# Contraction passes over 64 rows in place of zero-padded passes over 128, in a transformer block with a rotation (TensorE row counts)

## Chip, cores and metric

The kernel runs on one core of a Trainium2 chip. The metric is device time in microseconds (us) of one execution; lower is better.

## The reference, cut to what matters

Two layers follow one another on x of shape (8, 512, 576), with one condition vector of 576 numbers for each of the 8 batches. All of it is float32.

```python
# layer 0, a transformer block whose scales, shifts and gates come from the condition
ada = silu(c) @ W_ada + b_ada
shift_msa, scale_msa, gate_msa, shift_mlp, scale_mlp, gate_mlp = split(ada, 6)
h = layernorm(x) * (1 + scale_msa) + shift_msa
x = x + gate_msa * (attention(h, W_qkv, b_qkv, 16 heads of 36) @ W_proj + b_proj)
h = layernorm(x) * (1 + scale_mlp) + shift_mlp
x = x + gate_mlp * (gelu(h @ W_fc1 + b_fc1) @ W_fc2 + b_fc2)      # 576 -> 2304 -> 576
# layer 1, a rotation in a 64-dimensional subspace
U = qr(P).Q                                                        # (576, 64)
R = expm(A(c))                                                     # (8, 64, 64), A skew
z = x @ U
x = x + (z @ R - z) @ U.T
```

## The kernel before, in words

The width is 576 = 4 x 128 + 64, so each product over it is made of four full tiles of 128 rows and one remainder of `REM` = 64 rows (`KT` = 4, `PAR` = 128).

For accuracy each float32 operand of the large products is split in a high part (rounded to `fp32r`) and a low part (the rest), and a product is the sum high x high + high x low + low x high. `PASSES` lists these matmuls: three for each of the four full tiles, and two for the remainder. The first of those two has 128 rows, since the high and low halves of the remainder's weights are stacked in one tile. The second (weights tile 2*KT, activation tile 2*KT+1) has only 64 rows of data. `FULL_PASSES` is the same list with 128 rows in every entry, so here the last pass reads 64 more rows, which are zeros in the activation (`hT`, `h2T`), or ones and zeros in `aT` and `wlast` (below). A product is 14 matmuls in both lists. All 14 accumulate in one PSUM bank.

The program has four stages, each a block with a barrier behind it:

1. Setup (to about 72 us): the condition's product `ada`, the splitting of the attention's weights, and the projection's effective bias `beff`. True float32 products here (L385, L401) use row counts of 128 and 64, one after the other; each is two TensorE instructions.
2. Attention (about 72 to 1540 us): 8 batches, each of 64 slots (16 heads x 4). In every slot TensorE does the scores for a row maximum (L975, 108 rows), the scores for the exponential (L991, 109 rows) and the two products with the values (L1002, L1003). Between them, by the table `FIRST_SLOT`, it does the `units`: `v` (8 tiles per batch, L909, 128x288), `qk` (9 tiles per batch, L921, 128x512), `p` (projection, 8 tiles per batch, L954, 128x288), transposes `ln` and `tr`, and `el`, one step of an elimination (L963) that GpSimd (POOL) carries out for the QR. A unit's 14 matmuls are done in two halves of 7, in one slot or in two adjacent ones. TensorE issues all of this strictly in the order of the table; an `el` waits until POOL has masked a row (L529), and POOL gets to that after `divide` (L621), which waits for VectorE (DVE) to read a head's output.
3. Rotation (about 1545 to 1732 us): small products of 64 rows.
4. MLP (about 1732 us to the end): 16 chunks of 256 tokens, each of 18 steps (`FT`). A step is `fc1` (14 matmuls of 128x256, L1618) for the next tile of 128 hidden units and `fc2` (12 matmuls of 128x288, L1631) for this one. At eight of the 18 steps an extra stands between them: transposes `ln` and `t`, the product `z` with the rotation (L1665, true float32) and `o` (L1672). SP, ScalarE and DVE have queues of their own and follow by semaphores.

The bias of the projection is put into the last pass's spare rows: the spare rows of `aT` are 1.0, and `wlast` holds the remainder's weights in rows 0 to 63, the bias's high part in row 64 and its low part in row 96. The spare rows and columns of `hT`, `h2T`, `x2T`, `ecur`, `xs`, `UT` and `xa` are filled once; those of the MLP by six memsets of DVE (L1516 to L1521), for which SP and TensorE wait on the semaphore `padded` before they begin.

```python
PASSES += [(2 * KT, 2 * KT, PAR), (2 * KT, 2 * KT + 1, REM)]
FULL_PASSES = [(_w, _a, PAR) for _w, _a, _ in PASSES]
```

Of the kernel before, what the change touches and what calls it, by code (L numbers as in the profile page):

```python
# [10 lines left out]
RANK = 64  # L11
# [25 lines left out]
FULL_PASSES = [(_w, _a, PAR) for _w, _a, _ in PASSES]  # L37
# [115 lines left out]
def build(nc, x, cond_t, w_ada, b_ada, w_qk, b_qk, w_v, b_v, w_proj, b_proj, w_fc1, b_fc1, w_fc2,  # L153
# [18 lines left out]
    with every:  # L172
# [19 lines left out]
        wlast_done = sem("wlast_done")  # L192
# [8 lines left out]
        wlast = sb(attn, "wlast", [PAR, C], fp32r)  # L201
# [58 lines left out]
        with nc.Block() as block:  # L260
# [44 lines left out]
            @block.scalar  # L305
            def _(act):
                act.wait_ge(cond_in, 16)
                act.activation(siluT[:, :, :], cond[:, :, :], ACT.Silu).then_inc(silu_done, 1)
                for i, (src, dst, n, t) in enumerate(STAGES):
                    rows = PAR if t < KT else REM  # L310
                    act.wait_ge(stage_in[i % 3], 16 * (i // 3 + 1))
                    act.activation(dst[0:rows, t if t < KT else 2 * KT, :], stage[i % 3][0:rows, 0:n], ACT.Copy).then_inc(hi_done, 1)
                act.wait_ge(hi_done, len(STAGES))
                act.activation(wlast[0:REM, :], f32(wp[0:REM, 2 * KT, :]), ACT.Copy).then_inc(wlast_done, 1)

            @block.vector
            def _(dve):
                dve.wait_ge(silu_done, 1)
                dve.memset(siluT[REM:REM + 1, KT, :], 1.0).then_inc(silu_done, 1)
                dve.wait_ge(bvec_in, 48)  # L320
                dve.memset(bvb[:, :, :], 1.0).then_inc(bvb_done, 1)
                dve.wait_ge(bvb_done, 1)
                for t in range(KT + 1):
                    dve.tensor_scalar(bvb[:, t, :], bvb[:, t, :], bv[:, t:t + 1], None, ALU.mult).then_inc(bvb_done, 1)

                dve.wait_ge(g_mm, 1)
                dve.wait_ge(const_ready, 6)
                dve.tensor_copy(chol[:, 0:RANK], PB[5][0:RANK, 0:RANK]).then_inc(chol_init, 1)
# [12 lines left out]

                dve.wait_ge(bada_in, 16)
                for i, (c0, n) in enumerate(ADA_CHUNKS):
                    dve.wait_ge(ada_mm, i + 1)
                    dve.tensor_tensor(ada[:, c0:c0 + n], PB[i % 2][0:BATCH, 0:n], bada[:, c0:c0 + n], ALU.add).then_inc(ada_rows, 1)
                    split_lo(2 * i)
                    split_lo(2 * i + 1)
                    if i == 0:
                        for tt in range(TT):
                            normalise(dve, 0, tt)  # L350
                dve.wait_ge(adaT_mm, 1)
                for j in range(4):

                    for rows, f0, f1 in ((PAR, 0, KT), (REM, KT, KT + 1)):
                        dve.tensor_scalar(adaT[0:rows, j, f0:f1, :],
                                          PB[4][0:rows, 40 * j + 8 * f0:40 * j + 8 * f1].rearrange("p (f b) -> p f b", b=BATCH),
                                          float(j % 2), None, ALU.add).then_inc(adaT_done, 1)
                for i in range(2 * len(ADA_CHUNKS), len(STAGES)):
                    split_lo(i)
                dve.wait_ge(beff_step, KT + 1)  # L360
                for half in range(2):
                    dve.tensor_tensor(beff[:, half * HALF:(half + 1) * HALF], PB[2 + half][:, 0:HALF],
                                      bproj[:, half * HALF:(half + 1) * HALF], ALU.add).then_inc(beff_done, 1)
                dve.memset(f32(wlast[REM:PAR, :]), 0.0).then_inc(beff_done, 1)
                dve.wait_ge(beff_done, 3)
                dve.tensor_copy(bhi[:, :], beff[:, :]).then_inc(beff_done, 1)
                dve.tensor_copy(wlast[REM:REM + 1, :], beff[REM:REM + 1, :]).then_inc(beff_done, 1)
                dve.wait_ge(beff_done, 4)
                dve.tensor_tensor(wlast[96:97, :], beff[96:97, :], f32(bhi[96:97, :]), ALU.subtract).then_inc(beff_done, 1)
# [56 lines left out]
        xo = [sb(acts, f"xo{i}", [PAR, C]) for i in range(2)]  # L426

# [13 lines left out]
        CONSTANTS = RING + 6  # L441
# [44 lines left out]
        with nc.Block() as block:  # L486
# [278 lines left out]
            def _(dve):  # L765
# [3 lines left out]
                dve.memset(f32(hT[REM:PAR, A_PARTS - 1, :]), 0.0).then_inc(fixed, 1)  # L769
                dve.memset(f32(aT[REM:PAR, A_PARTS - 1, :]), 1.0).then_inc(fixed, 1)  # L770
# [112 lines left out]
            def _(pe):  # L883
# [20 lines left out]
                def v_tile(it, half, tt, part):  # L904
# [3 lines left out]
                    for (w, a, rows), first, last in halves(part, FULL_PASSES):  # L908
# [5 lines left out]
                def qk_tile(it, t, part):  # L914
# [5 lines left out]
                    for (w, a, rows), first, last in halves(part, FULL_PASSES):  # L920
# [22 lines left out]
                def project(it, qt, half, part):  # L943
# [8 lines left out]
                    for (w, a, rows), first, last in halves(part, FULL_PASSES):  # L952
                        weights = wlast[:, cols] if last else wp[0:rows, w, cols]
                        mm = pe.matmul(bank, aT[0:rows, a, :], weights, start=first, stop=last)  # L954
# [100 lines left out]
        UT = sb(every, "UT", [PAR, C])  # L1055
# [3 lines left out]
        xa_wide = sb(every, "xa", [PAR, (KT + 1) * PAR])  # L1059
        xa = xa_wide[:, 0:C]  # L1060
# [87 lines left out]
        with nc.Block() as block:  # L1148
# [32 lines left out]
            def _(pool):  # L1181
# [5 lines left out]
                pool.memset(xa_wide[:, C:(KT + 1) * PAR], 0.0).then_inc(fixed2, 1)  # L1187
                pool.wait_ge(fixed2, 2)
# [20 lines left out]
            def _(dve):  # L1209
# [16 lines left out]
                for half in range(2):  # L1226
                    dve.tensor_scalar(UT[0:RANK, half * HALF:(half + 1) * HALF], PB[3 + half][0:RANK, 0:HALF], su[:, 0:1], None, ALU.mult).then_inc(ut_done, 1)
# [75 lines left out]
            def _(pe):  # L1303
# [45 lines left out]
                for f in range(KT + 1):  # L1349
# [3 lines left out]
                    pe.matmul(PB[2 + f % 2][0:rows, :], UT[0:RANK, f * PAR:f * PAR + rows], flat(R), start=True, stop=True).then_inc(e_mm, 1)  # L1353
# [5 lines left out]
        xs_wide = sb(mlp, "xs", [PAR, CT, (KT + 1) * PAR])  # L1359
        xs = xs_wide[:, :, 0:C]  # L1360
# [4 lines left out]
        dzT = sb(mlp, "dzT", [PAR, PAR])  # L1365
        ecur = sb(mlp, "ecur", [PAR, KT + 2, RANK])
# [33 lines left out]
        padded = sem("padded")  # L1400
        PADS = 6
# [14 lines left out]
        with nc.Block() as block:  # L1416
            @block.sync
            def _(sp):
                sp.wait_ge(padded, PADS)

# [93 lines left out]
            def _(dve):  # L1514
                dve.sem_inc(k_free, 2)
                dve.memset(f32(h2T[0][REM:PAR, A_PARTS - 1, :]), 0.0).then_inc(padded, 1)  # L1516
                dve.memset(f32(h2T[1][REM:PAR, A_PARTS - 1, :]), 0.0).then_inc(padded, 1)
                dve.memset(x2T[REM:PAR, KT, :], 0.0).then_inc(padded, 1)
                dve.memset(ecur[:, KT:KT + 2, :], 0.0).then_inc(padded, 1)
                dve.memset(xs_wide[:, :, C:(KT + 1) * PAR], 0.0).then_inc(padded, 1)  # L1520
                dve.memset(UT[RANK:PAR, :], 0.0).then_inc(padded, 1)  # L1521
                dve.wait_ge(padded, PADS)

# [38 lines left out]
                def take(it, unit):  # L1562
# [10 lines left out]
                    elif kind == "z":  # L1573
                        dve.tensor_copy(dzT[:, :], G[pos % 2][:, 0:PAR]).then_inc(k_free, 1)
# [36 lines left out]
            def _(pe):  # L1611
                pe.wait_ge(padded, PADS)

                def fc1(m, ft, h):
                    if not isinstance(m, int) or m >= 2:
                        pe.wait_ge(g_lo, m - 1)
                    for i, (w, a, rows) in enumerate(FULL_PASSES):
                        mm = pe.matmul(F[ft % 2][:, 0:CH], w1[0:rows, w, ft * PAR:(ft + 1) * PAR], h[0:rows, a, :],  # L1618
                                       start=(i == 0), stop=(i == len(FULL_PASSES) - 1))
# [15 lines left out]
                def extra(b, j, unit):  # L1635
# [4 lines left out]
                    if kind in ("ln", "t"):  # L1640
                        if kind == "ln":
                            pe.wait_ge(ln2, (n + 1) * CT + tt + 1)
                            src = xa_wide[:, :]
                        else:
                            pe.wait_ge(x2_done, 2 * CT * (n - 1) + 2 * tt + 2)
                            src = xs_wide[:, tt, :]
# [7 lines left out]
                        pe.transpose(there[:, 0:PAR], src[:, KT * PAR:(KT + 1) * PAR], ident[:, :]).then_inc(k_full, 1)  # L1654
                    elif kind == "z":
# [4 lines left out]
                        wide = ecur[:, :, :].rearrange("p f e -> p (f e)")  # L1660
                        for f in range(KT + 1):
                            if f == KT:
                                pe.wait_ge(k_free, use + 2)
                                alone(pe)
                            mm = pe.matmul(here[:, 0:PAR], wide[:, f * RANK:f * RANK + PAR], x2T[:, f, :], start=(f == 0), stop=(f == KT))  # L1665
# [88 lines left out]
```

## Time and profile before

| What | Value |
|---|---|
| Median of 3 runs | 2816.71 us (2814.69 to 2818.42) |
| The profiled execution: its own time | 2816.71 us |
| The profiled execution: its span | 2815.0 us |
| Mean granted TensorE clock over the span | 0.926 |
| Busy: TensorE matmul (PE) | 2443.0 us, 87% of the span, 15225 matmuls |
| Busy: TensorE weight load (PEld) | 2071.6 us, 74% |
| Busy: DVE | 1450.4 us, 52% |
| Busy: ScalarE (ACT) | 1080.2 us, 38% |
| Busy: GpSimd (POOL) | 930.6 us, 33% |
| Mean DMA rate | 57 GB/s |

The span runs from the first to the last profiled instruction; the execution's own time is 1.7 us longer. A matmul's end is modelled, so its duration holds the time until its result is out, and matmuls in a row overlap: what one costs in a stream is the distance from its start to the next one's start. A granted clock of 1.00 is TensorE's upper level (2.4 GHz), and 0.5 the lower (1.2 GHz).

### The profile page before, as it was taken

To read this page: it belongs to the slowest core of one execution; us is meant where nothing else is said; L and a number is where in the kernel's file an instruction comes from. 1 tells how busy PE (TensorE), PEld (TensorE's weight loads), DVE (VectorE), ACT (ScalarE), POOL (GpSimd) and SP (SyncE) were. 2 spreads that over 40 slices of the span, in tenths; PEclk is the share of its full clock that TensorE was granted. 3 is DMA by queue.
4 is the path that set the end of the run, shared out by engine and by line. 5 is a ranking of instruction groups with operands and counts; after the bars stand their busy time and mean duration, and the time that the engine had idled before them with its cause. 6 is when DMAs were issued, how large, how long until landed. Compare 5 with 4: busy or idle time off the path is not lost. (4 is left out here: it accounts for less than half of the span.)

```text
span 2815.0 us, 49871 instructions
## 1 busy us (share of the span) xinstructions
PE 2443.0 (87%) x15225; PEld 2071.6 (74%) x15225; DVE 1450.4 (52%) x2967; ACT 1080.2 (38%) x2298; POOL 930.6 (33%) x1979
## 2 busy tenths in 40 slices
PE   6687979889798797897986657999999999999998
PEld 1566757667576575675754256999999999999998
DVE  3577776767767667667763264233223323333332
ACT  2265555555555455555552120222222222222221
POOL 1054544545545454454554370111111111111110
PEclk9798989989999898998997755999999999999999
DMA  6122121221212212222111631010111011101100
GB/s 216 34 72 60 56 83 46 74 61 56 83 46 73 59 51 63 61 73 61 55 50 39 199 97 44 10 37 27 46 35 41 26 37 31 37 26 37 32 28 26
DMA packets 90996, 160.95 MB, mean 57 GB/s; under 512 B 23488, under 2 KB 34960, under 8 KB 90704
## 3 DMA queue, kind: packets, MB, share of 16 engines
q1 hardware_dynamic: 77840, 110.61, 13.8%
q0 software_dynamic: 11856, 46.60, 5.0%
q8 instruction: 148, 2.42, 0.4%
q14 instruction: 128, 1.05, 0.1%
q10 hardware_dynamic: 1024, 0.26, 0.0%
HBM read 80.23 MB, written 20.30 MB: 36 GB/s over the span
## 5 line engine op out<-in xcount | busy, mean ns | idle before, releaser
L1618 PE MATMUL bank<-h2T,w 128*128 128x256 f32 x4032 | 531.3, 283 | 10.4 <-issue 7.6
L1618 PEld LDWEIGHTS bank<-h2T,w 128*128 128x128 f32 x4032 | 508.2, 191 | 12.0 <-issue 8.8
L1529 DVE TENSOR_TENSOR glo<-bank,ghi 128x256 fp32r<-128x256 f32 x288 | 122.2, 424 | 714.7 <-ACT bank L1499 714.7
L1631 PE MATMUL bank<-w,ghi 128*128 128x288 f32 x2304 | 482.8, 301 | 0.4
L709 ACT ACTIVATE phi<-bank 128x512 fp32r<-128x512 f32 x512 | 303.1, 592 | 306.4 <-PE bank L1003 280.0
L1498 ACT ACTIVATE ghi<-bank,b 128x256 fp32r<-128x256 f32 x288 | 136.9, 475 | 729.1 <-PE bank L1618 729.0
L838 DVE TENSOR_TENSOR plo<-pf,phi 128x512 fp32r<-128x512 f32 x512 | 365.4, 714 | 88.2 <-ACT pf L712 82.5
L831 DVE TENSOR_REDUCE negm<-bank 128x1 f32<-128x512 f32 x512 | 349.1, 682 | 103.9 <-PE bank L975 87.9
L1631 PEld LDWEIGHTS bank<-w,ghi 128*128 128x128 f32 x2304 | 369.4, 189 | 5.7 <-DVE x2T L1539 2.1
L1631 PE MATMUL bank<-w,glo 128*128 128x288 f32 x1152 | 341.2, 296 | 0.0
L712 ACT ACTIVATE pf<-bank 128x512 f32<-128x512 f32 x512 | 303.1, 592 | 0.0
L921 PE MATMUL bank<-hT,wqk 128*128 128x512 f32 x1008 | 259.6, 397 | 2.9 <-DVE hT L790 2.9
L1002 PE MATMUL bank<-phi,vv 128*73 128x512 f32 x512 | 237.5, 464 | 27.5 <-DVE plo L838 23.5
L975 PE MATMUL bank<-ks,qs 108*128 108x512 f32 x512 | 237.2, 464 | 20.7 <-issue 15.8
L991 PE MATMUL bank<-qs,ks 109*128 109x512 f32 x512 | 223.7, 437 | 11.6 <-ACT pf L712 10.9
L921 PEld LDWEIGHTS bank<-hT,wqk 128*128 128x128 f32 x1008 | 191.1, 190 | 47.1 <-DVE hT L790 3.3
L1631 PEld LDWEIGHTS bank<-w,glo 128*128 128x128 f32 x1152 | 216.3, 188 | 0.0
L1003 PE MATMUL bank<-plo,vv 128*73 128x512 f32 x512 | 214.9, 420 | 0.0
L963 PE MATMUL bank<-masked,ones 128*128 128x192 f32 x256 | 72.2, 366 | 112.8 <-issue 108.2
L1472 POOL TENSOR_TENSOR xs<-xs,x2T 128x288 f32<-128x288 f32 x64 | 49.5, 806 | 361.9 <-DVE x2T L1539 361.9
L909 PEld LDWEIGHTS bank<-wv,hT 128*128 128x128 f32 x896 | 139.5, 203 | 25.9 <-DVE qklo L802 16.4
L909 PE MATMUL bank<-wv,hT 128*128 128x288 f32 x896 | 150.8, 314 | 7.8 <-DVE qklo L802 7.8
(217 smaller groups left out, 3560.0 us busy)
## 6 DMA issues: line engine op xcount, KB each, us to landing
xln<-x POOLq DMA_DIRECT2D x16, 1152.0 KB, 6.4
qs<-qkhi SPq DMA_DIRECT2D x192, 72.0 KB
ks<-qkhi SPq DMA_DIRECT2D x192, 72.0 KB
wst<-w_fc POOLq DMA_DIRECT2D x34, 288.0 KB, 3.1
x_d<-xln POOLq DMA_DIRECT2D x32, 288.0 KB, 2.5
xa<-x_d SPq DMA_DIRECT2D x32, 288.0 KB, 2.8
xs<-x_d SPq DMA_DIRECT2D x16, 576.0 KB, 3.8
out<-xs SPq DMA_DIRECT2D x16, 576.0 KB, 2.9
```

The lines of the kernel that those rows point to most:

```text
L709: act.activation(phi[n % 2][:, :], S[n % 2][:, :], ACT.Exp, scale=SCALE).then_inc(exp_hi, 1)
L712: act.activation(pf[n % 2][:, :], S[n % 2][:, :], ACT.Exp, scale=SCALE).then_inc(exp_f, 1)
L831: dve.tensor_reduce(negm[m // TT % 2][:, m % TT:m % TT + 1], M[m % 2][:, :], AX.X, ALU.max, negate=True).then_inc(m_read, 1)
L838: dve.tensor_tensor(plo[n % 2][:, :], pf[n % 2][:, :], f32(phi[n % 2][:, :]), ALU.subtract).then_inc(p_lo, 1)
L909: mm = pe.matmul(G[g_bank(it, u)][:, 0:HALF], hT[0:rows, a, tt * PAR:(tt + 1) * PAR], wv[0:rows, w, half * HALF:(half + 1) * HALF], start= ...
L921: mm = pe.matmul(G[g_bank(it, u)][:, :], wqk[0:rows, w, t * PAR:(t + 1) * PAR], hT[0:rows, a, :], start=first, stop=last)
L975: pe.matmul(M[m % 2][:, :], qs[h % RING][0:STACK, qt * PAR:(qt + 1) * PAR], ks[h % RING][0:STACK, :], start=True, stop=True).then_inc(m_fu ...
L991: pe.matmul(S[m % 2][:, :], ks[h % RING][:, kt * PAR:(kt + 1) * PAR], qs[h % RING][:, :], start=True, stop=True).then_inc(s_full, 1)
L1002: pe.matmul(O[0:2 * HD + 1, :], v, phi[n % 2][:, :], start=(kt == 0), stop=False)
L1003: pe.matmul(O[0:2 * HD + 1, :], v, plo[n % 2][:, :], start=False, stop=(kt == TT - 1)).then_inc(pv, 1)
L1618: mm = pe.matmul(F[ft % 2][:, 0:CH], w1[0:rows, w, ft * PAR:(ft + 1) * PAR], h[0:rows, a, :], start=(i == 0), stop=(i == len(FULL_PASSES) ...
L1631: mm = pe.matmul(Y[2 * tt + half][:, 0:HALF], g[ft % 2][:, span], w2[:, ft, w, half * HALF:(half + 1) * HALF], start=(ft == 0 and i == 0), ...
```

## The change

`FULL_PASSES` goes, and `v`, `qk`, `p` and `fc1` use `PASSES`, so that the last of the 14 matmuls of each has 64 rows. The projection's bias no longer rides in spare rows: a matmul of its own, of 33 rows (`ones33` times `bias2`, with the bias's high part in row 0 and its low part in row 32), opens each projection tile. The last transposes of `ln` and `t` in the MLP write 64 columns in place of 128, `z` uses 64 columns of `ecur` instead of 128 and 64 rows in its last tile, and `o` has 64 rows. The fills of spare rows go, with the semaphore `padded`, as does one copy of ScalarE for `wlast`.

The first pair of lines with `halves` below stands in `v_tile`, and `qk_tile` is changed in the same way.

```diff
-FULL_PASSES = [(_w, _a, PAR) for _w, _a, _ in PASSES]
...
-                act.wait_ge(hi_done, len(STAGES))
-                act.activation(wlast[0:REM, :], f32(wp[0:REM, 2 * KT, :]), ACT.Copy).then_inc(wlast_done, 1)
...
-                dve.memset(f32(wlast[REM:PAR, :]), 0.0).then_inc(beff_done, 1)
+                dve.memset(f32(bias2[:, :]), 0.0).then_inc(beff_done, 1)
                 dve.wait_ge(beff_done, 3)
                 dve.tensor_copy(bhi[:, :], beff[:, :]).then_inc(beff_done, 1)
-                dve.tensor_copy(wlast[REM:REM + 1, :], beff[REM:REM + 1, :]).then_inc(beff_done, 1)
+                dve.tensor_copy(bias2[0:1, :], beff[0:1, :]).then_inc(beff_done, 1)
                 dve.wait_ge(beff_done, 4)
-                dve.tensor_tensor(wlast[96:97, :], beff[96:97, :], f32(bhi[96:97, :]), ALU.subtract).then_inc(beff_done, 1)
+                dve.tensor_tensor(bias2[32:33, :], beff[32:33, :], f32(bhi[32:33, :]), ALU.subtract).then_inc(beff_done, 1)
...
-                dve.memset(f32(hT[REM:PAR, A_PARTS - 1, :]), 0.0).then_inc(fixed, 1)
-                dve.memset(f32(aT[REM:PAR, A_PARTS - 1, :]), 1.0).then_inc(fixed, 1)
+                dve.memset(f32(ones33[:, :]), 1.0).then_inc(fixed, 1)
...
-                    for (w, a, rows), first, last in halves(part, FULL_PASSES):
+                    for (w, a, rows), first, last in halves(part, PASSES):
...
-                    for (w, a, rows), first, last in halves(part, FULL_PASSES):
-                        weights = wlast[:, cols] if last else wp[0:rows, w, cols]
-                        mm = pe.matmul(bank, aT[0:rows, a, :], weights, start=first, stop=last)
+                        pe.matmul(bank, ones33[:, :], bias2[:, cols], start=True, stop=False)
+                    for (w, a, rows), _, last in halves(part, PASSES):
+                        mm = pe.matmul(bank, aT[0:rows, a, :], wp[0:rows, w, cols], start=False, stop=last)
...
-                sp.wait_ge(padded, PADS)
...
-                dve.memset(f32(h2T[0][REM:PAR, A_PARTS - 1, :]), 0.0).then_inc(padded, 1)
-                dve.memset(f32(h2T[1][REM:PAR, A_PARTS - 1, :]), 0.0).then_inc(padded, 1)
-                dve.memset(x2T[REM:PAR, KT, :], 0.0).then_inc(padded, 1)
-                dve.memset(ecur[:, KT:KT + 2, :], 0.0).then_inc(padded, 1)
-                dve.memset(xs_wide[:, :, C:(KT + 1) * PAR], 0.0).then_inc(padded, 1)
-                dve.memset(UT[RANK:PAR, :], 0.0).then_inc(padded, 1)
-                dve.wait_ge(padded, PADS)
...
-                pe.wait_ge(padded, PADS)
...
-                    for i, (w, a, rows) in enumerate(FULL_PASSES):
+                    for i, (w, a, rows) in enumerate(PASSES):
                         mm = pe.matmul(F[ft % 2][:, 0:CH], w1[0:rows, w, ft * PAR:(ft + 1) * PAR], h[0:rows, a, :],
-                                       start=(i == 0), stop=(i == len(FULL_PASSES) - 1))
+                                       start=(i == 0), stop=(i == len(PASSES) - 1))
...
-                        pe.transpose(there[:, 0:PAR], src[:, KT * PAR:(KT + 1) * PAR], ident[:, :]).then_inc(k_full, 1)
+                        pe.transpose(there[0:REM, 0:PAR], src[:, KT * PAR:C], ident[:, :]).then_inc(k_full, 1)
...
-                            mm = pe.matmul(here[:, 0:PAR], wide[:, f * RANK:f * RANK + PAR], x2T[:, f, :], start=(f == 0), stop=(f == KT))
+                            mm = pe.matmul(here[0:RANK, 0:PAR], ecur[0:rows, f, :], x2T[0:rows, f, :], start=(f == 0), stop=(f == KT))
```

## Rows read from the trace of the kernel before

**Rows 1.** Windows: busy time of each engine, granted clock (PEclk), DMA share, GB/s.

```profile
82.00:1540.00 1458.00, 1224.90 (x6059) 933.53 (x6058) 1004.40 (x1864) 771.67 (x1569) 709.39 (x1699) 0.92 0.21 60
1740.00:2815.00 1075.00, 1053.12 (x8251) 1040.57 (x8251) 322.24 (x852) 267.02 (x670) 130.63 (x166) 0.99 0.11 33
42.50:67.50 25.00, 20.88 (x74) 7.07 (x73) 8.54 (x19) 5.88 (x9) 3.24 (x6) 1.00 0.55 167
```

**Rows 2.** Chain that ended last, in an MLP step: start, us, instructions merged.

```profile
1846.73 0.44 PE bank L1650 x4
...
1847.28 1.60 PE bank L1631 x12
1848.88 1.69 PE bank L1618 x14
```

**Rows 3.** Timeline, TensorE, setup, L385: start, duration, rows*columns of weights.

```profile
43.09 0.59 PE L385 MATMUL bank<-wada,siluT 128*8 128x512 f32 x1
43.62 0.59 PE L385 MATMUL bank<-wada,siluT 64*8 64x512 f32 x1
44.05 0.59 PE L385 MATMUL bank<-wada,siluT 64*8 64x512 f32 x1
44.57 0.60 PE L385 MATMUL bank<-wada,siluT 128*8 128x512 f32 x1
```

**Rows 4.** Timeline, TensorE, setup, L401, whose weights have 128 columns.

```profile
66.19 0.41 PE L401 MATMUL bank<-stage,bvb 128*128 128x288 f32 x1
66.43 0.41 PE L401 MATMUL bank<-stage,bvb 128*128 128x288 f32 x1
66.77 0.51 PE L401 MATMUL bank<-stage,bvb 64*128 64x288 f32 x1
67.11 0.40 PE L401 MATMUL bank<-stage,bvb 64*128 64x288 f32 x1
```

**Rows 5.** Timeline, TensorE, rotation, L1316, from 128 to 65 rows.

```profile
1604.82 0.38 PE L1316 MATMUL bank<-scratch,siluT 128*8 128x256 f32 x1
1605.04 0.38 PE L1316 MATMUL bank<-scratch,siluT 65*8 65x256 f32 x1
```

**Rows 6.** Timeline, TensorE, starts after idle time and what follows (bracket: idle before, releaser).

```profile
757.94 0.46 PE L1002 MATMUL bank<-phi,vv 128*73 128x512 f32 x1 [0.42 <-DVE plo L838]
758.24 0.39 PE L1003 MATMUL bank<-plo,vv 128*73 128x512 f32 x1
758.47 0.39 PE L975 MATMUL bank<-ks,qs 108*128 108x512 f32 x1
...
2140.66 0.38 PE L1618 MATMUL bank<-h2T,w 128*128 128x256 f32 x1 [1.47 <-issue]
2140.88 0.40 PE L1618 MATMUL bank<-h2T,w 128*128 128x256 f32 x2
...
573.87 0.30 PE L901 MATMUL bank<-ident,xln 128*128 128x128 f32 x1 [1.25 <-DVE hT L790]
574.01 0.38 PE L901 MATMUL bank<-ident,xln 128*128 128x128 f32 x2
```

**Rows 7.** Lines by form, TensorE: count | busy, mean ns | idle before, releasers.

```profile
L1618 PE MATMUL bank<-h2T,w 128*128 128x256 f32 x4032 | 531.3, 283 | 10.4 <-issue 7.6 <-DVE h2T L1560 2.8
L921 PE MATMUL bank<-hT,wqk 128*128 128x512 f32 x1008 | 259.6, 397 | 2.9 <-DVE hT L790 2.9
```

**Rows 8.** Timeline, POOL and then TensorE, one elimination step of the sixth batch.

```profile
1036.74 0.43 POOL L621 TENSOR_TENSOR early<-oraw,recip 128x144 f32<-128x144 f32 x1 [4.77 <-DVE oraw L849]
...
1046.27 0.40 PE L963 MATMUL bank<-masked,ones 128*128 128x192 f32 x1 [2.47 <-POOL masked L529]
```

**Rows 9.** Waits of TensorE: us in total, times, longest.

```profile
PE bank L963 <- issue: 108.2, 32, 6.7
```

**Rows 10.** Timeline, DVE, and chain, the start of the MLP block.

```profile
1732.49 0.27 DVE L1516 MEMSET h2T<- 64x256 f32 x1 [3.23 <-PEq L1148]
...
1734.43 1.08 PE bank L1650 x4
```

More of the change, by code:

```diff
@@ L191, in build @@
         hi_done, lo_done, beff_step = sem("hi_done"), sem("lo_done"), sem("beff_step")
-        wlast_done = sem("wlast_done")
         bvec_in, bvb_done, beff_done = sem("bvec_in"), sem("bvb_done"), sem("beff_done")
@@ L200, in build @@
         wp = sb(attn, "wp", [PAR, W_PARTS, C], fp32r)
-        wlast = sb(attn, "wlast", [PAR, C], fp32r)
+        bias2 = sb(attn, "bias2", [33, C], fp32r)
         bqk = sb(attn, "bqk", [PAR, QK_TILES])
@@ L426, in build @@
         xo = [sb(acts, f"xo{i}", [PAR, C]) for i in range(2)]
+        ones33 = sb(acts, "ones33", [33, PAR], fp32r)
         masked_row = sb(acts, "masked", [PAR, 3 * RANK])
@@ L440, in build @@
         X, XM, XA = PB[7][:, 0:TT * OW], PB[7][0:TT, 0:PAR], PB[7][:, :].rearrange("p (f t) -> p f t", t=PAR)
-        CONSTANTS = RING + 6
+        CONSTANTS = RING + 5
         modulated, hT_hi = sem("modulated"), sem("hT_hi")
@@ L919, in qk_tile @@
                         pe.wait_ge(g_free, g_use(it, u) + 1)
-                    for (w, a, rows), first, last in halves(part, FULL_PASSES):
+                    for (w, a, rows), first, last in halves(part, PASSES):
                         mm = pe.matmul(G[g_bank(it, u)][:, :], wqk[0:rows, w, t * PAR:(t + 1) * PAR], hT[0:rows, a, :],
@@ L951, in project @@
                             pe.wait_ge(g_free, g_use(it, ("tr", qt)) + 3)
-                    for (w, a, rows), first, last in halves(part, FULL_PASSES):
-                        weights = wlast[:, cols] if last else wp[0:rows, w, cols]
-                        mm = pe.matmul(bank, aT[0:rows, a, :], weights, start=first, stop=last)
+                        pe.matmul(bank, ones33[:, :], bias2[:, cols], start=True, stop=False)
+                    for (w, a, rows), _, last in halves(part, PASSES):
+                        mm = pe.matmul(bank, aT[0:rows, a, :], wp[0:rows, w, cols], start=False, stop=last)
                     if part == 1:
@@ L1054, in build @@
         b1 = sb(every, "b1", [PAR, FT])
-        UT = sb(every, "UT", [PAR, C])
+        UT = sb(every, "UT", [RANK, C])
         CH = 2 * PAR
@@ L1058, in build @@
         CHUNKS = BATCH * NC
-        xa_wide = sb(every, "xa", [PAR, (KT + 1) * PAR])
-        xa = xa_wide[:, 0:C]
+        xa = sb(every, "xa", [PAR, C])
         stats2 = sb(every, "stats2", [PAR, 2, 6])
@@ L1186, in _ @@
                 pool.memset(mhalf2[:, :], -0.5).then_inc(fixed2, 1)
-                pool.memset(xa_wide[:, C:(KT + 1) * PAR], 0.0).then_inc(fixed2, 1)
-                pool.wait_ge(fixed2, 2)
+                pool.wait_ge(fixed2, 1)
                 chunk_invert(pool, 0, 0)
@@ L1226, in _ @@
                 for half in range(2):
-                    dve.tensor_scalar(UT[0:RANK, half * HALF:(half + 1) * HALF], PB[3 + half][0:RANK, 0:HALF], su[:, 0:1], None, ALU.mult).then_inc(ut_done, 1)
+                    dve.tensor_scalar(UT[:, half * HALF:(half + 1) * HALF], PB[3 + half][0:RANK, 0:HALF], su[:, 0:1], None, ALU.mult).then_inc(ut_done, 1)
                 for v in range(NV):
@@ L1352, in _ @@
                         pe.wait_ge(e_done, f - 1)
-                    pe.matmul(PB[2 + f % 2][0:rows, :], UT[0:RANK, f * PAR:f * PAR + rows], flat(R), start=True, stop=True).then_inc(e_mm, 1)
+                    pe.matmul(PB[2 + f % 2][0:rows, :], UT[:, f * PAR:f * PAR + rows], flat(R), start=True, stop=True).then_inc(e_mm, 1)
         rot.close()
@@ L1358, in build @@
         every.enter_context(mlp)
-        xs_wide = sb(mlp, "xs", [PAR, CT, (KT + 1) * PAR])
-        xs = xs_wide[:, :, 0:C]
+        xs = sb(mlp, "xs", [PAR, CT, C])
         h2T = [sb(mlp, f"h2T{i}", [PAR, A_PARTS, CH], fp32r) for i in range(2)]
@@ L1364, in build @@
         x2T = sb(mlp, "x2T", [PAR, KT + 1, PAR])
-        dzT = sb(mlp, "dzT", [PAR, PAR])
-        ecur = sb(mlp, "ecur", [PAR, KT + 2, RANK])
+        dzT = sb(mlp, "dzT", [RANK, PAR])
+        ecur = sb(mlp, "ecur", [PAR, KT + 1, RANK])
         gate2 = sb(mlp, "gate2", [PAR, C])
@@ L1399, in build @@
         gate2_in, e_in, gb2_done, xs_biased, x2_done, out_done = (sem(n) for n in ("gate2_in", "e_in", "gb2_done", "xs_biased", "x2_done", "out_done"))
-        padded = sem("padded")
-        PADS = 6
         outc = out.rearrange("b (t p) c -> b p t c", p=PAR)
@@ L1573, in take @@
                     elif kind == "z":
-                        dve.tensor_copy(dzT[:, :], G[pos % 2][:, 0:PAR]).then_inc(k_free, 1)
+                        dve.tensor_copy(dzT[:, :], G[pos % 2][0:RANK, 0:PAR]).then_inc(k_free, 1)
                     else:
@@ L1642, in extra @@
                             pe.wait_ge(ln2, (n + 1) * CT + tt + 1)
-                            src = xa_wide[:, :]
+                            src = xa[:, :]
                         else:
                             pe.wait_ge(x2_done, 2 * CT * (n - 1) + 2 * tt + 2)
-                            src = xs_wide[:, tt, :]
+                            src = xs[:, tt, :]
                         pe.wait_ge(k_free, use + 1)
@@ L1659, in extra @@
                         alone(pe)
-                        wide = ecur[:, :, :].rearrange("p f e -> p (f e)")
                         for f in range(KT + 1):
+                            rows = PAR if f < KT else REM
                             if f == KT:
```

## Prediction, made before the changed kernel was run

> **What bounds the kernel now.** I read the windows first, to see which stage is held by which engine. In the MLP's 1075 us TensorE is busy for 1053 at a clock of 0.99, the other engines for less than a third [rows 1]: it is TensorE-bound almost without a gap. In the attention's 1458 us it is busy for 1225, so there is slack somewhere. Then I read the chain through an MLP step: 14 matmuls of fc1 in 1.69 us (0.12 each) and 12 of fc2 in 1.60 us (0.133 each), back to back [rows 2]. 18 x 16 such steps of 3.29 us are 947 us of the stage. Whatever is added between two matmuls there comes out at the end in full. The waits show that the attention's slack sits in front of L963, the elimination's broadcast: 108 us in 32 waits [rows 9]. Last I looked in the timeline for places where TensorE already passes between 64 and 128 rows, since that is what the change brings into every product.
>
> **What a change of row count costs.** In the setup's L385 (weights of 8 columns, 512 moving columns) two matmuls of 64 rows start 0.43 us apart, but the step from 128 to 64 rows takes 0.53 and the one from 64 to 128 rows 0.52 [rows 3]: 0.09 us more each way. In L401 (weights of 128 columns) matmuls start 0.24 apart. From the last of 128 rows to the first of 64 it is 0.34, and from there to the next, which has 64 rows too, 0.34 again [rows 4]. The first excess is the wait before the new weights may be loaded, the second the load itself, which elsewhere hides under the matmul before and here lies open. Together 0.20 us for one switch. Both are at the full clock [rows 1], so they hold as they stand for the stages in question. That a load of 128 columns lies open for 0.10 us is also seen with the fp32r operands of fc1: after idle time the second matmul starts 0.22 after the first [rows 6] where 0.12 is usual. With 73 columns (L1002) it is 0.30 for 0.23, or 0.07. With an identity (L901) it is 0.14 for 0.11, or 0.03 [rows 6, 2]. I take **0.198 us** (0.093 + 0.105) into a pass with 128 columns of weights, 0.16 into L1002 and 0.12 into a transpose.
>
> The step from 128 to 65 rows (L1316) takes 0.22, as do 256 columns at L385's rate of 512 in 0.43 [rows 5, 3], and 108 follows 128 in 0.23 as one L1003 follows another 512-column pass [rows 6]. So it isn't any difference in rows that costs; the boundary lies between 64 and 65, and 33 rows and 64 rows are on its other side.
>
> The Trainium skill has the reason in TensorEngine Tiling (Array Packing), Key Properties: changing the tiling mode, not just the tile, drains the engine. [...] The row has 0.09 for this part, and I go by the row.
>
> **MLP.** Each of the 288 fc1 tiles (4032 matmuls by 14 [rows 7]) goes into its 64-row pass and out again: 288 x 2 x 0.198 = 114.0 us. 64 of the ways out lead into a transpose and cost 0.08 less: -4.9. Each of the 32 `z` gets a 64-row last tile, two more switches: 32 x 2 x 0.198 = 12.7. `o` has 64 rows, follows fc1's 64-row pass and goes to fc2, so it adds no switch of its own. The narrower outputs (64 columns) change nothing: the moving columns stay the same. The six memsets in front of the block go: TensorE started 1.9 us after the first of them [rows 10]: -1.9. Sum: **+119.9**.
>
> **Attention.** The 136 units of `v` and `qk` (1008/14 = 72 `qk` [rows 7], and 64 `v`, 8 a batch) have one 64-row pass each, whose way out is into L1002: 136 x (0.198 + 0.16) = 48.7. The 64 `p` tiles have that too, and ahead of it the new 33-row matmul: 0.133 for itself (288 columns, as in fc2 [rows 2]) and two switches: 64 x (0.358 + 0.133 + 0.396) = 56.8. Together 105.5 if all of it is on the path. Part of it is not. POOL's work for an elimination step starts when DVE has read a head's output, and in the stretch shown it ends 9.5 us later with TensorE waiting for its last 2.5 us [rows 8]. Switches in that stretch eat this wait and cost nothing. By the slot table, such waits (slots 21, 33, 40, 49, and 57 in some batches) have about 5.5 unit ends in their stretches per batch: 5.5 x 8 x 0.358 = 16 us are hidden. If this cover is worth nothing, the 16 us are back. The rest of the waits [rows 9] lies where no unit stands. DVE and ScalarE are later by what TensorE is later and have room. Leaving out ScalarE's copy to `wlast` and the fills of `hT` and `aT` is worth under 1 us, which I put at -0.5. Sum: **+89**.
>
> **Total.** 119.9 + 89 = +209 us. The profiled execution's own time, 2816.7, is also the median, 1.7 above its span. So 2816.7 + 209 = **3026 us**, +7.4%.
>
> **Bounds.** There are 576 + 64 = 640 switches in the MLP, 272 + 256 = 528 in the attention. If the load of the new weights stays hidden and only the 0.093 is paid, this is 1168 x 0.093 = 108.6, plus 8.5 for the bias matmuls, less 8 hidden and 2.4 saved: +107, or 2923. If every switch costs 0.198 and nothing is hidden: 231.3 + 8.5 - 2.4 = +237, or 3054. The narrow outputs of `z` (64 columns at 128 rows) appear in no float32 product of the trace that stands between wider ones. If they count as a switch as well, 32 x 2 x 0.198 = 12.7 more. If they could gain anything, it would be half of a weight load that is hidden anyway, nothing.
>
> **Rivals.**
> - *Only the wait, not the load (8%).* For it: an instruction's weights might be fetched while the old ones drain. Against it: rows 4 show the second 0.10. 2923 us.
> - *Fewer rows cost nothing here (6%).* All switches that the trace shows are in true float32 products of two instructions; the passes of fc1, `v`, `qk` and `p` are fp32r with one, and none of these has 64 rows before. If they switch freely, what is left is the bias matmuls (+8.5, some of it hidden) against 2.4 saved: 2816.7 + 6 - 2 = 2821 us, not measurably slower. It decides as soon as a switch costs less than about 5 ns (5.6 us over 1168). Against it: the load lies open in fp32r after idle time just as in float32 [rows 6, 4], so the mechanism is common. The Trainium skill puts it this way in TensorE: Matmul & The Clock Gate, Why this matters for your kernels: a single matmul of 32 rows takes the time of one of 128. The trace agrees for the matmul itself: 512 columns take 0.43 with 64 rows and 256 columns 0.22 with 128 [rows 3, 5]. The way into and out of it is what costs.
> - *The granted clock falls too (10%).* The gaps bring TensorE's streaming share in the MLP from nearly all to about 3.29 of 3.69 us. At the lower level four transposes take 1.08 us instead of 0.44 [rows 10, 2], so work there takes at least twice as long. If a twentieth of the stage's 1195 us fell to it, that would be some 60 us more: 3086 us. Against it: the clock in the attention is 0.92 with TensorE busy for 84% and long waits in it [rows 1], and the added gaps are of 0.2 us.
> - *As forecast (73%).* The other 3% go to something that makes it faster.
>
> **Numbers.** A difference of 0.2% (5.6 us) is what a measurement here can tell. The range is 2923 to 3085: from the first rival's price to the forecast's upper end with `z`'s switches (3067) and a small share of the clock's case. It leaves out the case of free passes and the worse part of the clock's. Faster 0.03, same 0.04, slower 0.93.
>
> **What the profile after would show.** In the MLP the start after a last fc1 pass (now 64*128) should come 0.10 late and the one behind it again, and the same at the way out: a step of 3.69 us instead of 3.29. TensorE's matmul count rises by 64. PEld loses its overlap at each switch. The waits at L963 shrink by some 15 us. The clock stays at 0.99 in the MLP. The prediction is wrong if fc1's 14 passes plus fc2's 12 still take 3.3 us, if the excess is near 0.2 instead of 0.4 a step, or if the attention grows by much less than the MLP does, which would mean that slack covers more than POOL's waits.

## The result and the profile after

| | Before | After |
|---|---|---|
| Median of the timed runs | 2817.06 us (2814.69 to 2818.42, 4 runs) | 2993.02 us (2987.70 to 2996.78, 4 runs) |
| The profiled execution: own time, span | 2816.7, 2815.0 us | 2989.7, 2987.6 us |
| Mean granted TensorE clock over the span | 0.926 | 0.926 |

The changed kernel is slower: ratio 1.0622, 95% interval 1.0604 to 1.0641, or +176 us by the medians and +172.6 by the spans. I forecast 3026 us, +209, so a good part more than came.

By stage (from the first `ln` transpose to the start of the last projection matmul, from there to the MLP's first transpose, and from there to the end, each read from the traces):

| Stage | Before | After | Difference | Forecast |
|---|---|---|---|---|
| Setup | 80.7 | 82.3 | +1.7 | 0 |
| Attention | 1457.5 | 1523.6 | +66.1 | +89 |
| Rotation, to the MLP's first transpose | 196.3 | 191.9 | -4.4 | -1.9 (the memsets) |
| MLP | 1080.6 | 1189.8 | +109.2 | +121.8 |

The windows of the two large stages (they answer to [rows 1]) show the same mean clock as before, 0.92 and 0.99:

```profile
82.30:1606.00 1523.70, 1324.32 (x6128) 946.94 (x6128) 1006.94 (x1863) 773.63 (x1569) 700.42 (x1701) 0.92 0.20 58
1797.80:2987.60 1189.80, 1167.95 (x8256) 1065.12 (x8256) 327.83 (x860) 268.02 (x673) 130.30 (x166) 0.99 0.10 30
```

The chain through an MLP step (answers to [rows 2]): fc2 now needs 1.78 us for its 12 matmuls and fc1 1.86 for its 14, where it was 1.60 and 1.69. In the last pair, behind transposes, fc2 is back at 1.60: the way out was paid by the transposes.

```profile
1877.43 1.78 PE bank L1611 x12
1879.21 1.86 PE bank L1598 x14
...
1884.71 0.59 PE bank L1630 x4
1885.30 0.11 PE bank L1634
1885.41 1.60 PE bank L1611 x12
```

And the timeline across fc1's last pass, single matmuls (start, duration, rows*columns of the weights):

```profile
2202.05 0.28 PE L1598 MATMUL bank<-h2T,w 128*128 128x256 f32 x1
2202.26 0.38 PE L1598 MATMUL bank<-h2T,w 64*128 64x256 f32 x1
2202.57 0.40 PE L1611 MATMUL bank<-w,ghi 128*128 128x288 f32 x1
2202.81 0.29 PE L1611 MATMUL bank<-w,ghi 128*128 128x288 f32 x1
```

This is the pattern of [rows 4], now in fp32r. The 64-row pass starts 0.21 after the last full one (0.12 is usual), the next full one 0.31 after it, and the one behind that 0.24 (0.13 is usual). The first excess, 0.09, is the wait on the way in. The second, 0.19, I take for the narrow pass's own weight load lying open (0.10) and the wait on the way out (0.09). The third, 0.10, is the full pass's load. Over the 165 steps without an extra the median of a step went from 3.267 to 3.640 us: **0.373 us for one narrow pass**, 0.187 a switch.

By form, the passes that stand alone in their mode have durations 0.10 longer than the full ones of the same line (283 and 397 ns in [rows 7]), which is the open load:

```profile
L1598 PE MATMUL bank<-h2T,w 64*128 64x256 f32 x288 | 109.3, 379 | 0.0
...
L917 PE MATMUL bank<-hT,wqk 64*128 64x512 f32 x72 | 35.8, 497 | 0.0
```

The waits of TensorE, after (answer to [rows 9]):

```profile
PE bank L959 <- issue: 92.0, 31, 6.7
...
PE bank L948 <- DVE qklo L798: 3.9, 12, 0.3
...
PE bank L905 <- DVE qklo L798: 2.5, 6, 0.4
```

And three rows of before that belong beside them:

```profile
PE bank L954 <- DVE qklo L802: 7.9, 20, 0.5
PE bank L909 <- DVE qklo L802: 7.8, 21, 0.6
...
PE bank L963 <- POOL masked L529: 4.0, 4, 2.5
```

The row of [rows 9] shrank by 16 us, and the four waits of the same line that before has under POOL's name (4.0 us) are gone, so the wait for the elimination fell by 20. But the waits of projection and `v` tiles for a bank that DVE empties (`qklo`) shrank too, by 9 us together. That cover is not in my sum.

The equal means hide one place where the clock did fall. Behind the last slot of the attention stand the last eight projection tiles, in pairs, with TensorE idle for about 1.5 us before each pair. The windows of that stretch, before and then after:

```profile
1508.01:1538.27 30.26, 22.07 (x137) 20.41 (x136) 7.36 (x17) 4.68 (x13) 8.17 (x13) 0.83 0.08 30
```

```profile
1561.15:1605.92 44.77, 36.58 (x146) 29.85 (x144) 7.36 (x17) 4.68 (x13) 7.72 (x12) 0.61 0.05 20
```

It grew by 14.5 us. What the change costs there at the full clock can be read from a pair that ran wholly at it: 4.94 us in the kernel e7 of experiment 7 (1507.69 to 1512.63), 3.78 before (1522.47 to 1526.25), so 1.16 us a pair and 4.6 for the four. My estimate for the lower clock is the rest, 10 of the attention's 66 us.

### The profile page after: what moved, and what is told of

Same layout as the page of the kernel before. It is cut to its first block and busy times, and to the rows that moved or that the text cites. A ratio compares the mean times of both kernels' runs of the same rounds, so it can differ in the third digit from the quotient of the medians.

```text
span 2987.6 us, 49987 instructions
## 1 busy us (share of the span) xinstructions
PE 2653.3 (89%) x15289; PEld 2107.4 (71%) x15289; DVE 1456.9 (49%) x2960; ACT 1081.5 (36%) x2297; POOL 920.5 (31%) x1978
## 5 line engine op out<-in xcount | busy, mean ns | idle before, releaser
L1598 PE MATMUL bank<-h2T,w 128*128 128x256 f32 x4032 | 583.9, 290 | 7.4 <-issue 4.6
L1598 PEld LDWEIGHTS bank<-h2T,w 128*128 128x128 f32 x4032 | 525.2, 190 | 47.5 <-issue 6.0
L1611 PE MATMUL bank<-w,ghi 128*128 128x288 f32 x2304 | 494.8, 307 | 0.0
L1611 PEld LDWEIGHTS bank<-w,ghi 128*128 128x128 f32 x2304 | 362.7, 188 | 37.8 <-issue 11.5
L917 PE MATMUL bank<-hT,wqk 128*128 128x512 f32 x1008 | 273.8, 405 | 2.9 <-DVE hT L786 2.9
L905 PE MATMUL bank<-wv,hT 128*128 128x288 f32 (+1 forms) x896 | 163.7, 322 | 3.9 <-DVE qklo L798 2.5
L905 PEld LDWEIGHTS bank<-wv,hT 128*128 128x128 f32 (+1 forms) x896 | 144.8, 204 | 31.3 <-DVE qklo L798 12.2
L950 PE MATMUL bank<-wp,aT 128*128 128x288 f32 (+1 forms) x896 | 163.6, 325 | 0.0
```

Of the source, the lines that this page charges most:

```text
L905: mm = pe.matmul(G[g_bank(it, u)][:, 0:HALF], hT[0:rows, a, tt * PAR:(tt + 1) * PAR], wv[0:rows, w, half * HALF:(half + 1) * HALF], start= ...
L917: mm = pe.matmul(G[g_bank(it, u)][:, :], wqk[0:rows, w, t * PAR:(t + 1) * PAR], hT[0:rows, a, :], start=first, stop=last)
L1611: mm = pe.matmul(Y[2 * tt + half][:, 0:HALF], g[ft % 2][:, span], w2[:, ft, w, half * HALF:(half + 1) * HALF], start=(ft == 0 and i == 0), ...
```

## The experiments

Each is timed in turns with the kernel before on one chip, the groups on different chips. Ratios are to it, with a 95% interval; times of stages are from one profiled execution each.

**1. The MLP's part alone (e1_mlp).** Setup and attention of the kernel before, the rotation's small edits and the MLP of the changed one.

```diff
-                    for i, (w, a, rows) in enumerate(FULL_PASSES):
+                    for i, (w, a, rows) in enumerate(PASSES):
...
```

> The MLP's part of the change alone (64-row last pass in fc1, z and o narrow, narrow last transposes, no fills of spare rows in the MLP); setup and attention as before. Theory (a switch costs about 0.19 us and the MLP has no slack): +109 us as in the trace of the full change, so about 2926. Rival (the attention's smaller growth means that a switch is cheaper than 0.19, and the MLP's share was partly something else): under +95.

Measured 2924.31 us against 2814.38, ratio 1.0389 (1.0366 to 1.0412), +110 us; its MLP takes 1192.6 us, its attention 1454.8. The rival is out: the MLP pays the full price, and the shortfall of the attention isn't a cheaper switch.

**2. The attention's part alone (e2_att).** The changed attention in front of the MLP of before.

```diff
-                    for (w, a, rows), first, last in halves(part, FULL_PASSES):
+                    for (w, a, rows), first, last in halves(part, PASSES):
...
```

> The attention's part alone (64-row last pass in v, qk and p, bias matmul of 33 rows); MLP as before. Theory (parts add up, and the attention pays 105 less what waits hide): +66 us as in the trace of the full change, about 2883. Rival (the stages influence one another through the granted clock): more than 8 us off that.

Measured 2877.76, ratio 1.0227 (1.0203 to 1.0250), +63 us; attention 1521.6, MLP 1079.0. 110 + 63 is the 176 of the whole change within the noise, so the two parts add up. The eight tiles behind the last slot took 44.5 us here too, at a clock of 0.63.

**3. Another row count above 64 (e3_rows96).**

```diff
+PASSES_96 = PASSES[:-1] + [(2 * KT, 2 * KT + 1, 96)]
...
-                    for i, (w, a, rows) in enumerate(FULL_PASSES):
+                    for i, (w, a, rows) in enumerate(PASSES_96):
```

> Kernel before with 96 rows instead of 128 in the last pass of v, qk and fc1 (424 units, 848 changes of row count). Theory (only crossing from more than 64 rows to 64 or fewer costs): within 3 us of before, 2817. Rival (any change of the row count between matmuls drains the array): 848 changes at 0.19 less what is hidden, some +150.

Measured 2816.11 against 2814.38, ratio 0.9999 (0.9984 to 1.0013). The projection keeps its 128 rows, because its bias sits in them. The 424 narrower passes cost nothing, and their durations are those of the full ones (by form; fc1's full passes 283 ns):

```profile
L1619 PE MATMUL bank<-h2T,w 96*128 96x256 f32 x288 | 81.8, 284 | 0.0
...
L922 PE MATMUL bank<-hT,wqk 96*128 96x512 f32 x72 | 28.5, 396 | 0.0
```

It is the crossing to 64 rows or fewer that costs, not a change of row count.

**4 and 5. The bias matmul of its own, with 128 rows (e4_bias128) and with 33 (e5_bias33),** all other passes with 128 rows. `onesb` and `bias2` have 128 rows or 33, and the spare rows of `aT` are zeros.

```diff
+                        pe.matmul(bank, onesb[:, :], bias2[:, cols], start=True, stop=False)
-                    for (w, a, rows), first, last in halves(part, FULL_PASSES):
-                        weights = wlast[:, cols] if last else wp[0:rows, w, cols]
-                        mm = pe.matmul(bank, aT[0:rows, a, :], weights, start=first, stop=last)
+                    for (w, a, rows), _, last in halves(part, FULL_PASSES):
+                        mm = pe.matmul(bank, aT[0:rows, a, :], wp[0:rows, w, cols], start=False, stop=last)
```

> Kernel before with the projection's bias as a matmul of its own, but of 128 rows (zeros in the spare ones), nothing else changed. Theory (only the 64 matmuls' own streaming is added, some of it under waits): +4 to +9 us. Rival (an extra matmul at the head of the tile costs more by what it waits for): over +12.

> As e4 (bias matmul of its own in the kernel before, all other passes of 128 rows), but with 33 rows: 128 switches, alone of their kind. Theory (each costs up to 0.198, and those into a pass that waited for its bank anyway are partly free): e4 plus 12 to 25 us, about 2833 to 2845. Rival (33 rows don't count as the narrow mode, or the switch at a tile's head is wholly hidden): e4 within 3 us.

Measured 2820.60, ratio 1.0024 (1.0011 to 1.0038), +6 us, and 2850.36, ratio 1.0116 (1.0099 to 1.0132), +31. The attention takes 1464.2 and 1484.5 us in the two profiles. So the 64 matmuls as such cost 6 to 7 us, as forecast, and their 33 rows another 20 (by stage) to 25 (by medians), at the upper end: 0.16 to 0.19 for each of 128 switches.

**6. The bias matmul behind the 64-row pass (e9_biaslast),** in the changed kernel.

```diff
-                        pe.matmul(bank, ones33[:, :], bias2[:, cols], start=True, stop=False)
-                    for (w, a, rows), _, last in halves(part, PASSES):
-                        mm = pe.matmul(bank, aT[0:rows, a, :], wp[0:rows, w, cols], start=False, stop=last)
+                    for (w, a, rows), first, _ in halves(part, PASSES):
+                        pe.matmul(bank, aT[0:rows, a, :], wp[0:rows, w, cols], start=first, stop=False)
                     if part == 1:
+                        mm = pe.matmul(bank, ones33[:, :], bias2[:, cols], start=False, stop=True)
```

> The changed kernel with the 33-row bias matmul moved from the head of each projection tile to its end, right behind the 64-row pass; the same work. Theory (64 and 33 rows are one mode, so 128 switches go, less what was hidden): 12 to 25 us under the changed kernel, about 2965 to 2980. Rival (33 after 64 rows is a switch too): within 5 us of it, 2990.

Measured 2972.30, ratio 1.0548 (1.0530 to 1.0565), 21 us under the changed kernel; attention 1495.3 for 1523.6. Not all of it is the switches' own price: 11 of the stage's 28 us lie in the eight tiles behind the last slot, which took 33.4 us at a clock of 0.86 for 44.8 at 0.61. The timeline at a tile's end decides between theory and rival:

```profile
1053.97 0.29 PE L949 MATMUL bank<-wp,aT 128*128 128x288 f32 x1
1054.19 0.40 PE L949 MATMUL bank<-wp,aT 64*128 64x288 f32 x1
1054.43 0.29 PE L951 MATMUL bank<-bias,ones 33*128 33x288 f32 x1
1054.65 0.46 PE L998 MATMUL bank<-phi,vv 128*73 128x512 f32 x1
```

Into the 64-row pass it is 0.22 (0.13 usual): the wait. From 64 to 33 rows it is 0.24, of which 0.13 is streaming and 0.10 the open load of the 64-row pass, with no second wait. 64 and 33 rows are one mode.

**7. Without the elimination: e6 (wide) and e7 (narrow).** POOL's masks and steps are left out of the kernel before and of the changed one, and TensorE doesn't wait for them; so the QR's factorisation is missing from both, and only their distance is read.

```diff
-                    if n in ELIM_SLOT and is_there(b, 0):
-                        h = ELIM_SLOT[n]
-                        (sign_mask if phase else cholesky_mask)((b - phase * (BATCH // 2)) * HEADS + h)
...
-                    pe.wait_ge(row_masked, it * HEADS + h + 1)
```

> Kernel before without the elimination on POOL (no masks and steps, so the factorisation behind U is left out; TensorE's el matmuls and DVE's reads of them stay, without the wait for POOL). Base for e7. Both theories: the 108 us of waits at el go, about 2700, to be compared with e7 alone.

> The changed kernel with the same left out as in e6. Theory A (the part of the switches that the attention doesn't show is hidden under waits for POOL): the distance to e6 is about 210 us (110 MLP, 100 attention) instead of 173. Theory B (it is hidden at the openings of units that wait for a bank, and the price in L1002's direction is lower): the distance stays within 8 us of 173. From the slots of the two traces I expect something between, about 195.

Measured 2716.64 (ratio 0.9640, 0.9624 to 0.9656) and 2911.29 (1.0333, 1.0315 to 1.0350): distance 195 us, between the theories as expected. The attention takes 1353.9 and 1442.3 us, so the change costs it 88.4 without POOL and 66.1 with it: by the stages **22 us are hidden under the waits for POOL** (forecast 16), and from the 105.5 that I had without any cover 17 are still missing. Both stage differences hold some lower clock behind the last slot, though, about 10 us in the one from before to after and 5 in the one from e6 to e7 (29.2 and 38.9 us, less 4.6). Without it they are 56 and 83, so 27 us under POOL and 22 missing. The slots that ran at the full clock say nearly the same: by their medians over batches 2 to 6 a batch grew by 7.6 us from before to after and by 10.2 from e6 to e7, where my prices ask for 13.2. In eight batches that is 21 us under POOL and 24 elsewhere. The timelines of one slot (the 15th of the sixth batch) show where. A projection tile opens after a `qk` tile whose bank DVE must empty first. Without the change (e6):

```profile
976.33 0.39 PE L984 MATMUL bank<-qs,ks 109*128 109x512 f32 x1
977.26 0.40 PE L948 MATMUL bank<-wp,aT 128*128 128x288 f32 x1 [0.54 <-DVE qklo L796]
...
977.63 0.43 PE L948 MATMUL bank<-wp,aT 128*128 128x288 f32 x2
```

With it (e7):

```profile
1028.52 0.40 PE L980 MATMUL bank<-qs,ks 109*128 109x512 f32 x1
1029.26 0.40 PE L942 MATMUL bank<-bias,ones 33*128 33x288 f32 x1 [0.34 <-DVE qklo L792]
1029.59 0.40 PE L944 MATMUL bank<-wp,aT 128*128 128x288 f32 x1
...
1029.82 0.43 PE L944 MATMUL bank<-wp,aT 128*128 128x288 f32 x2
```

The idle time is 0.54 in the one and 0.34 in the other. The way out of the `qk` tile's 64-row pass lies between that tile's end, which sets DVE off, and this opening; it takes 0.2 us of a wait that was there anyway. The way in to the 33-row matmul is free as well: from the opening to the third matmul it is 0.37 us in e6 and 0.56 in e7, and the 0.19 more is one switch (the way out), not two. Over batches 2 to 6 the slots of this kind (6, 14, 17, 26, 29 and 61) grew by 2.0 us a batch less between e6 and e7 than my prices say, 16 us in 8 batches, the larger part of what is missing; slots 21, 50 and 54 add 1.0 a batch. By kind of wait, `qklo` fell from 20.1 us in e6 to 9.4 in e7, and L1002's wait for DVE's `plo` from 36.9 to 31.1. Another 2.5 us lie in the pairs behind the last slot. There the first tile opens after idle time, and the second tile's 33-row matmul follows a 64-row pass without a switch, so eight tiles cost 4.6 us and not the 8 x 0.887 = 7.1 of my sum.

**8. The 64-row pass of `v` and `qk` early in the product (e11_early, beside e7 once more as e7_again).**

```diff
+NARROW_INSIDE = PASSES[:3] + PASSES[-1:] + PASSES[3:-1]
...
-                    for (w, a, rows), first, last in halves(part, PASSES):
+                    for (w, a, rows), first, last in halves(part, NARROW_INSIDE):
```

> As e7 (changed kernel, elimination left out), but with the 64-row pass of v and qk as the fourth of the 14 instead of the last. The crossings are as many, but both now lie ahead of the product's end. Theory (the way out of a last pass is partly free because the next unit would wait for VectorE to empty the bank anyway, in some 7 of the 64 slots): the attention grows by 8 to 16 us against e7, of which about 5 because the way out leads to weights of 128 columns instead of 73. Rival (the way out of a last pass is just cheaper than forecast everywhere): within 5 us of e7.

> The same kernel as e7, on the same chip as e11, so that the two are compared side by side: 2911 us, as before, and an attention stage of 1442 us in its profile.

Measured 2928.96 (ratio 1.0406, 1.0372 to 1.0441) and 2915.52 (1.0353, 1.0325 to 1.0381): +13 us side by side; attention 1453.3 and 1446.4. By the stages it is 7 us, under the theory's 8 to 16 and over the rival's 5. But the stretch behind the last slot took 44.4 us in the new profile of e7, 38.9 in the first and 39.1 in e11; without it e11 is 12 us above the one and 11 above the other. The intervals of the two ratios overlap slightly, so the size is loose. The slots are not: 6, 14, 17 and 26 grow by 0.15 to 0.24 us each, though 14, 17 and 26 hold no part of a `v` or `qk` tile. What they had hidden came back once the way out stood ahead of the product's end. Slots 13 and 25 gained part of it again.

**9. `z`, `o` and the last transposes narrow, fc1 wide (e8_zo).** In the MLP of before.

```diff
-                            mm = pe.matmul(here[:, 0:PAR], wide[:, f * RANK:f * RANK + PAR], x2T[:, f, :], start=(f == 0), stop=(f == KT))
+                            mm = pe.matmul(here[0:RANK, 0:PAR], ecur[0:rows, f, :], x2T[0:rows, f, :], start=(f == 0), stop=(f == KT))
...
```

> Kernel before with only z, o and the last transposes of the MLP narrow (64 output columns, 64 rows in z's last tile and in o); fc1 and the attention keep 128 rows. Theory (a price for each crossing of the row boundary, none for 64 output columns at 128 rows): 128 crossings of 0.15 to 0.2, less 1.3 saved in fills: +18 to +24 us, about 2838. Rival (64 output columns are a mode of their own): at least 12 us more.

Measured 2844.35 against 2814.81, ratio 1.0098 (1.0071 to 1.0126), +29.5, above the theory's 24 and short of what the rival asked for (12 more than the theory), so the time alone doesn't decide. A step with `z` went from 4.376 to 4.840 us, one with `o` from 4.240 to 4.625; the transposes' steps didn't change. 32 x (0.464 + 0.385) = 27.2. The timeline at the head of `z`, here and then in the kernel before:

```profile
2227.87 0.28 PE L1609 MATMUL bank<-h2T,w 128*128 128x256 f32 x1
2228.08 0.32 PE L1656 MATMUL bank<-x2T,ecur 128*64 128x128 f32 x1
```

```profile
2214.88 0.28 PE L1618 MATMUL bank<-h2T,w 128*128 128x256 f32 x1
2215.00 0.27 PE L1665 MATMUL bank<-x2T,ecur 128*128 128x128 f32 x1
```

0.21 instead of 0.12 on the way into a matmul of 128 rows and 64 output columns: for plain matmuls 64 columns are a mode too, and `z` crosses three times (into 128*64, into 64*64, out). The rival's mechanism was right here, its size too large.

**10. fc1's 64-row pass in the middle (e10_inside),** otherwise e1.

```diff
+NARROW_INSIDE = PASSES[:7] + PASSES[-1:] + PASSES[7:-1]
...
-                    for i, (w, a, rows) in enumerate(PASSES):
+                    for i, (w, a, rows) in enumerate(NARROW_INSIDE):
```

> As e1 (only the MLP's part of the change), but with fc1's 64-row pass as the eighth of the 14 instead of the last. Same number of crossings, both between fc1's own passes. o no longer shares its mode with fc1's end: 64 crossings more. Theory (a fixed price wherever it stands): e1 plus 5 to 12 us, about 2932. Rival (part of the price comes from the change of bank or of column count at the tile's end): clearly under e1, 2900 or less.

Measured 2949.48, ratio 1.0472 (1.0441 to 1.0504), 25 us over e1. A step without an extra takes 3.640 us, exactly as in e1: the price is the same at these two places in the product. What grew are the steps with extras, which used to share fc1's way out: `o` by 0.366, `z` by 0.171, transposes by 0.045 us, in sum 32 x 0.537 + 64 x 0.045 = 20. My expectation of 5 to 12 counted the crossings around `o` too cheaply and left `z` out.

## Why the prediction was right, and where it missed

The time came out inside the range, 33 us under the forecast, and the mechanism is the one forecast. Part of that nearness is luck: the attention hid more than I had, and some 10 us of lower clock that I hadn't counted came back on top. The last of the signs that I gave for being wrong, an attention that grows by much less than the MLP, came in part: 66 us for 109.

- **What bounds the kernel: right.** The MLP took nearly every added gap in full (e1), the attention had slack at the elimination.
- **Price of a switch: right, slightly high.** 0.198 forecast from [rows 4], 0.187 measured over 165 steps. The MLP's forecast of +121.8 came out at 109.2. By the medians of its steps it is 160 x 0.373 + 64 x 0.327 + 32 x 0.657 (`z`) + 32 x 0.390 (`o`) = 114: 4 us less in the plain steps and 4 in those with `z`. Of the other 5, 3 are TensorE's waits in front of fc1, which fell from 7.6 us to 4.6; the rest is open.
- **The wait and the load are two parts, both paid: right.** The rival with the wait alone asked for 2923 us; the three excesses of 0.09, 0.19 and 0.10 us in the timeline after decide against it. The rival with free passes is out too (the full price shows in fp32r). The one with the clock is out for the MLP (0.99 before and after) and for the mean (0.926), but not for the end of the attention, where the clock fell from 0.83 to 0.61.
- **The rows that matter: right.** 96 rows cost nothing, 33 and 64 are one mode (e3, e9). One support for it was misread: in [rows 6] L1003 follows its 512-column neighbour after 0.30 us, behind idle time, so the row has no 0.23 to set beside that of the 108 rows. e3 carries the point instead. The rule of the Trainium skill (TensorEngine Tiling (Array Packing), Key Properties), that it is the change of mode and not of tile that drains the array, agrees with 0.24 from 64 to 33 rows, which holds no second wait. By the fixed part of the warm latency that the Trainium skill gives in TensorE: Matmul & The Clock Gate, Single matmul latency (398/2.4 = 166 ns), an emptied array would make the wait 0.17 us and a switch 0.27 (an estimate). The trace does not agree: the wait is 0.09.
- **"The narrower outputs (64 columns) change nothing": wrong.** They are a mode of their own (e8). In the sum it hardly shows, because in the changed kernel `z` follows fc1's 64-row pass, and the way out of that one mode is the way into the other: a `z` step grew by 0.284 us more than a plain one, against 0.396 forecast.
- **The cover in the attention: the step that missed.** "Part of it is not [on the path]" was put at 16 us; it is 39 by the stage, and 49 without the lower clock at its end. POOL's waits hide 22 of the 39 (27 of the 49). The other 17 (22) I didn't count: for the most part tile openings that wait for DVE to empty a bank. I wrote that DVE and ScalarE "have room", and didn't ask what of a switch lies between the event that sets DVE off and the wait for it. The row that would have told me was in the waits of the kernel before: 15.7 us for `qklo` in 41 waits. I haven't tried a third bank in place of two, so that it would take this wait away is not shown.
- **The clock at the end of the attention: not foreseen.** I had asked only whether the MLP's clock falls. Why it falls in those eight tiles is not shown: e9, with the bias matmuls moved behind the 64-row passes and the same idle times, has 0.86 there.
- **Memsets and the extra bias matmul: about right**, 6 us for the latter (e4). The rotation's -4.4 us has the 1.9 in it; the rest, like setup's +1.7, is within what these stages differ by from run to run (setup took 78.4 to 82.8 us in the profiles of the other kernels).

No kernel tried here beats the one before, and none of the experiments points to one.

## What to carry to other kernels

Before trimming a matmul's contraction or output to its true size, look whether the trimmed size is 64 or less while its neighbours are above: then each way in and out costs some 0.19 us, more than the whole pass, and zero padding (or spare rows that carry a bias) is cheaper; trimming to 96 is free and gains nothing. If narrow matmuls can't be avoided, put them next to each other, and directly behind a wait. When a cost is added to an engine that waits now and then, go through every kind of wait and ask whether the cost falls between the event that starts the other engine and the wait for it; only then is it hidden.

## What the runs showed of the hardware that I had not expected

- A plain matmul of 128 rows with 64 output columns, after one with 128, starts 0.09 us late (0.21 for 0.12), while a transpose with 64 output columns does not: the transposes' steps were 3.822 us before and 3.823 in e8.
- The way out of a narrow pass costs less when transposes follow: the steps with them grew by 0.327 us (3.822 to 4.149), the plain ones by 0.373.
- The switches left the MLP's clock at 0.99, but not the clock everywhere: in the eight projection tiles behind the last slot, already broken up by idle times of 1.5 us, it fell from 0.83 to 0.61 (0.63 in e2), and was 0.86 with 128 switches fewer in the attention (e9).
